# Two-layer cross-attention block with an MLP: first loads over two queues, a woven scale chain, and logits inside the folding of values

## What was changed

Five edits. The context's first two chunks go to the queue of SP and the first key weights to that of ACT. The last two `offset_bias` calls move behind the first low halves of M, and the second scale chain (`m_scale(l, 1)`) is woven between the eight chunks of two low halves. The second tile's logits are issued in the middle of the folding of values instead of ahead of it, with other orders of high halves, low halves and softmax steps on ScalarE and VectorE. The matmul that spreads the constant row over the partitions goes behind the third tile's logits, into the other accumulator. At the start of the MLP the second activation's high and low halves go ahead of the next batch's norm. `tile_top` is cut in two parts, `tile_logits` for one group of heads and `tile_maxima`.

```diff
--- before.py
+++ after.py
@@ -322,8 +322,9 @@
                     sp.wait_ge(s_pv, n)
                 sp.dma_start_transpose(pt_lo[:], ph[:, 1]).then_inc(s_ptlo, 16)
 
-            for h in range(2):
-                sp.dma_start(mreg[:, h, 0:BLK], w_d[0, WK, h]).then_inc(s_wk0[h], 16)
+            for c in range(C // 2):
+                sp.dma_start(cT[:, c, :], ctx_d[:, c * BS:(c + 1) * BS]).then_inc(s_ctx0[c], 16)
+            sp.dma_start(mreg[:, 1, 0:BLK], w_d[0, WK, 1]).then_inc(s_wk0[1], 16)
             load_wk(0, 1)
             load_orow(0)
             load_wq(0, 0)
@@ -540,9 +541,11 @@
                         pool.wait_ge(s_fc2, n - 1)
                     g.tensor_scalar(gh[:, f % 2, 0], g32[:, f % 2], up[:, UP_G:UP_G + 1], 1.0,
                                     ALU.mult, ALU.mult).then_inc(s_ghi, 1)
-                    if more and f % 3 == 0:
+                    if more and f % 3 == 0 and n:
                         rstd_mlp(m)
                     if more and f % 3 == 1:
+                        if n == 1:
+                            rstd_mlp(m)
                         affine_mlp(m)
                     if b == 0 and 8 <= f < 12:
                         add_crow_mlp(f - 8)
@@ -626,7 +629,8 @@
                     act.wait_ge(s_pthi[(n - 1) % 2], 16 * ((n - 1) // 2 + 1))
                 a.activation(ph[:, 0], ls[:, n % 2], ACT.Copy, scale=TOP).then_inc(s_phi, 1)
 
-            for c in range(C):
+            act.dma_start(mreg[:, 0, 0:BLK], w_d[0, WK, 0]).then_inc(s_wk0[0], 16)
+            for c in range(C // 2, C):
                 act.dma_start(cT[:, c, :], ctx_d[:, c * BS:(c + 1) * BS]).then_inc(s_ctx0[c], 16)
             act.dma_start(vec[:], vec_d).then_inc(s_vec, 16)
             for l in range(LAYERS):
@@ -645,20 +649,22 @@
                         rows_hi(base + 1)
 
                 rows_hi(base + 2)
-                exps(base)
                 act.wait_ge(s_vwsc, l + 1)
                 act.wait_ge(s_csum, H * (l + 1))
                 vw_hi(l, 0)
+                exps(base)
                 vw_hi(l, 1)
                 probs_hi(base)
                 vw_hi(l, 2)
+                vw_hi(l, 3)
+                vw_hi(l, 4)
                 exps(base + 1)
-                vw_hi(l, 3)
+                vw_hi(l, 5)
                 rows_hi(base + 3)
-                for j in range(4, J):
-                    vw_hi(l, j)
+                vw_hi(l, 6)
+                vw_hi(l, 7)
                 act.wait_ge(s_crowmm, l + 1)
-                a.activation(crow[:], acc[0][:], ACT.Copy).then_inc(s_crow, 1)
+                a.activation(crow[:], acc[1][:], ACT.Copy).then_inc(s_crow, 1)
                 for i in range(2, T):
                     probs_hi(base + i - 1)
                     exps(base + i)
@@ -751,16 +757,56 @@
                 link(v.tensor_scalar(dn_l[:, grp:grp + 1], dn[:, UP_M + grp:UP_M + grp + 1], QK_SCALE / XTOP, None,
                                      ALU.mult))
 
+            def m_lo_chunk(l, h, c):
+                dve.wait_ge(s_mhi, 2 * (H * l + h) + c // 2 + 1)
+                last = v.scalar_tensor_tensor(m16[:, h, :, c, 1, :],
+                                              pairs[h % 2][:, c * BS:(c + 1) * BS].rearrange("p (b s) -> p b s", b=B),
+                                              msc[:, h // GH, c:c + 1], m16[:, h, :, c, 0, :],
+                                              ALU.mult, ALU.subtract)
+                if c % 2:
+                    last.then_inc(s_mlo, 1)
+
             def m_lo(l, h):
...
+            def mark(instruction):
+                chained[0] += 1
+                instruction.then_inc(s_dve, 1)
+
+            def marked():
+                dve.wait_ge(s_dve, chained[0])
+
+            def m_lo_and_scale(l, h, grp):
+                at = gm_layer(l) + 2 * grp
+                o = l * V_LAYER + V_LNS
+                dn_g, up_g = dn[:, UP_M + grp:UP_M + grp + 1], up[:, UP_M + grp:UP_M + grp + 1]
+                m_lo_chunk(l, h, 0)
+                dve.wait_ge(s_gm, 2 + 3 * l + grp)
+                mark(v.tensor_scalar(bound[:, 0:1], gm[:, at:at + 1], gm[:, at + 1:at + 2], bound[:, 1 + l:2 + l],
+                                     ALU.mult, ALU.mult))
+                m_lo_chunk(l, h, 1)
+                marked()
+                mark(v.tensor_scalar(dn_g.bitcast(U32), bound[:, 0:1].bitcast(U32), EXP_MASK, None, ALU.bitwise_and))
+                m_lo_chunk(l, h, 2)
+                marked()
+                mark(v.tensor_scalar(dn_g, dn_g, 2.0 ** -80, None, ALU.max))
+                m_lo_chunk(l, h, 3)
+                marked()
+                mark(v.reciprocal(up_g, dn_g))
+                m_lo_chunk(l, h + 1, 0)
+                marked()
+                mark(v.tensor_scalar(up_g, up_g, TOP, None, ALU.mult))
+                m_lo_chunk(l, h + 1, 1)
+                marked()
+                v.tensor_scalar(msc[:, grp], vec[:, o:o + C], up_g, None, ALU.mult).then_inc(s_msc, 1)
+                mark(v.tensor_scalar(dn_g, dn_g, 1.0 / TOP, None, ALU.mult))
+                m_lo_chunk(l, h + 1, 2)
+                marked()
+                mark(v.tensor_scalar(dn_l[:, grp:grp + 1], dn_g, QK_SCALE / XTOP, None, ALU.mult))
+                m_lo_chunk(l, h + 1, 3)
+                marked()
+                dve.wait_ge(s_msc, G * l + grp + 1)
 
             def look_mag(l, n):
                 dve.wait_ge(s_look[n % 2], 16 * (FC // 2 * l + n // 2 + 1))
@@ -806,14 +852,21 @@
                                            v16[:, b, j, 0], ALU.mult, ALU.subtract).then_inc(s_vlo, 1)
 
             def tile_top(n):
+                tile_logits(n, 0)
+                tile_logits(n, 1)
+                tile_maxima(n)
...
@@ -873,8 +926,9 @@
                         probs_lo(base - 1)
                         tile_out(base - 2)
                     wq_mag(l, j)
-                    offset_bias(l, 2 * j)
-                    offset_bias(l, 2 * j + 1)
+                    if j < J - 1:
+                        offset_bias(l, 2 * j)
+                        offset_bias(l, 2 * j + 1)
                     k_mag(l, j)
                     if l and j == 3:
                         tile_out(base - 1)
@@ -884,9 +938,13 @@
                         m_scale(l, 0)
                 m_max(l, 1)
                 for h in range(H):
-                    if h == GH - 2:
-                        m_scale(l, 1)
-                    m_lo(l, h)
+                    if h < 2:
+                        m_lo(l, h)
+                        offset_bias(l, H - 2 + h)
+                    elif h == GH - 2:
+                        m_lo_and_scale(l, h, 1)
+                    elif h != GH - 1:
+                        m_lo(l, h)
                     if h % 2:
                         look_mag(l, h // 2)
                 for j in range(J):
@@ -913,25 +971,29 @@
                 v.tensor_reduce(lm[:, at + 2:at + 3], mw[:], AX.X, ALU.max).then_inc(s_lm, 1)
                 norm_rows(base + 2)
                 row_stats(base + 3)
-                tile_top(base)
+                tile_logits(base, 0)
                 dve.wait_ge(s_gm, 4 + 3 * l)
                 link(v.tensor_scalar(bound[:, 0:1], gm[:, at:at + 1], gm[:, at + 1:at + 2], float(K), ALU.mult, ALU.mult))
                 power(bound[:, 0:1], UP_VW)
                 v.tensor_scalar(dn_vw[:], dn[:, UP_VW:UP_VW + 1], 1.0 / TOP, None, ALU.mult).then_inc(s_vwsc, 1)
                 dve.wait_ge(s_vwsc, l + 1)
+                tile_logits(base, 1)
+                tile_maxima(base)
 
                 vw_lo(l, 0)
+                vw_lo(l, 1)
                 tile_sums(base)
-                vw_lo(l, 1)
+                vw_lo(l, 2)
+                vw_lo(l, 3)
+                probs_lo(base)
                 tile_top(base + 1)
-                vw_lo(l, 2)
-                probs_lo(base)
+                vw_lo(l, 4)
                 norm_rows(base + 3)
                 row_stats(base + 4)
-                vw_lo(l, 3)
+                vw_lo(l, 5)
                 tile_sums(base + 1)
-                for j in range(4, J):
-                    vw_lo(l, j)
+                vw_lo(l, 6)
+                vw_lo(l, 7)
                 for i in range(2, T):
                     late = last_layer and i >= 6
                     q = (i - 6) // 2
@@ -995,11 +1057,13 @@
                     n = FC * b + f
                     m = TPB * (b + 1) + f // 3
                     more = b + 1 < B and f < 12
-                    g_lo(n)
+                    if n != 1:
+                        g_lo(n)
                     if n == 0:
                         tile_out(ATT - 1)
                         w_lo(MLP_AHEAD + 1)
                         w_lo(MLP_AHEAD + 2)
+                        g_lo(1)
                     if b and f == 0:
                         batch_out(b - 1)
                     if more and f % 3 == 0:
@@ -1098,6 +1162,7 @@
                 pe.wait_ge(s_pthi[slot], 16 * (n // 2 + 1))
                 if i == 0:
```

(25 more changed lines are left out.)

## What the kernel has to compute

```python
def _cross_attention(q_in, kv_in, wq, bq, wk, bk, wv, bv, wo, bo, bias_k, bias_v):
    qh = (q_in @ wq + bq).reshape(b, q_len, H, K)
    kh = (kv_in @ wk + bk).reshape(b, t, H, K)
    vh = (kv_in @ wv + bv).reshape(b, t, H, K)
    kh = concatenate([kh, broadcast_to(bias_k, (b, 1, H, K))], axis=1)
    vh = concatenate([vh, broadcast_to(bias_v, (b, 1, H, K))], axis=1)
    weights = softmax(einsum('bqhk,bthk->bhqt', qh, kh) / sqrt(K), axis=-1)
    ctx = einsum('bhqt,bthk->bqhk', weights, vh).reshape(b, q_len, H * K)
    return ctx @ wo + bo

def _forward(x, xf, ...):
    x = x + _cross_attention(_layer_norm(x, ln1_scale, ln1_offset), xf, ...)   # layer 1
    x = x + _cross_attention(_layer_norm(x, ln2_scale, ln2_offset), xf, ...)   # layer 2
    h = _layer_norm(x, ln_mlp_scale, ln_mlp_offset)
    return x + gelu(h @ w_fc1 + b_fc1, approximate=False) @ w_fc2 + b_fc2
# x (4, 512, 512), xf (4, 64, 512); H = 16 heads of K = 128, D = 512, F = 2048; all float32
```

## Baseline

| What | Value |
|---|---|
| median of 3 runs | 936.87 us (934.9 to 937.26) |
| profiled execution, its own time | 933.96 us |
| its span | 932.1 us |
| PE (TensorE matmul) busy | 908.1 us, 97% |
| DVE (VectorE) busy | 592.0 us, 64% |
| ACT (ScalarE) busy | 386.5 us, 41% |
| POOL (GpSimd) busy | 373.6 us, 40% |
| granted TensorE clock | 1.0 in the whole span |

### Profiler output for the unedited kernel

The page is one execution under the profiler, slowest core; times in us unless marked ns, Lnnn a source line. Parts: engine busy times, 40 slices in busy tenths (PEclk is TensorE's granted clock), DMA queues, the critical chain, the costliest instruction groups (busy, mean ns, idle before and its releaser), DMA issues.

```text
span 932.1 us, 12065 instructions
## 1 busy us (share of the span) xinstructions
PE 908.1 (97%) x4164; PEld 478.3 (51%) x4164; DVE 592.0 (64%) x987; ACT 386.5 (41%) x1012; POOL 373.6 (40%) x399
## 2 busy tenths in 40 slices
PE   7999989999999999998999999999999999999998
PEld 5888623444445788833444444444444444444443
DVE  4988696877775888868788886667542343232112
ACT  1384385565454176367455555544212111111111
POOL 0086224445541039213446774256545425341111
PEclk9999999999999999999999999999999999999999
DMA  9845251345877625312344486710010101001001
GB/s 325 321 169 171 69 135 34 69 80 113 170 176 218 215 98 176 89 24 29 62 79 96 87 190 165 232 23 12 12 57 12 23 34 32 15 12 46 1 1 45
DMA packets 147521, 91.34 MB, mean 98 GB/s; under 512 B 120450, under 2 KB 121090, under 8 KB 146436
## 3 DMA queue, kind: packets, MB, share of 16 engines
q1 hardware_dynamic: 146740, 89.94, 36.1%
q10 hardware_dynamic: 720, 0.62, 0.2%
HBM read 56.99 MB, written 4.19 MB: 66 GB/s over the span
## 4 chain that ended last, share of the span: by engine, by line
PE 88%; DVE 6%; DMA 2%; POOL 1%; issue 1%; ACT 1%; SPq 0%; ACTq 0%; DVEq 0%; POOLq 0%
PE pair L1089 17%; PE kvp L1124 17%; PE pair L1139 17%; PE acc L1109 16%; PE kvp L1032 12%; PE pair L1052 5%; DVE vreg L805 2%; DMA ls<-ctxT_dram 1%; PE acc L1044 1%; PE kvp L1070 1%; PE pair L1070 1%; PE acc L1070 1%; DVE tot L826 1%; DVE mreg L758 1%; DVE qk_bias L979 0%
## 5 line engine op out<-in xcount | busy, mean ns | idle before, releaser
L979 DVE SCALAR_TENSOR_TENSOR qk_bias<-qk_bias,up 128x512 f16<-128x512 f32 x64 | 73.9, 1155 | 194.3 <-POOL qk_bias L541 194.3
L1139 PE MATMUL pair<-mreg,qk_bias 128*128 128x512 f16 x768 | 176.1, 379 | 2.5 <-DVE qk_bias L979 2.4
L1089 PE MATMUL pair<-mreg,hT 128*128 128x512 f16 x768 | 170.6, 379 | 1.1 <-issue 1.1
L684 ACT ACTIVATE qk_bias<-kvp,vec,dn_f 128x512 f32<-128x512 f32 x64 | 49.8, 778 | 209.5 <-PE kvp L1124 209.2
L1124 PE MATMUL kvp<-mreg,vreg 128*128 128x512 f16 x576 | 132.1, 379 | 0.0
L620 ACT ACTIVATE ls<-ls,ntop 128x64 f32<-128x64 f32 x512 | 125.2, 333 | 0.0
L1139 PEld LDWEIGHTS pair<-mreg,qk_bias 128*128 128x128 f16 x768 | 74.9, 98 | 93.7 <-DVE qk_bias L979 3.8
L1089 PEld LDWEIGHTS pair<-mreg,hT 128*128 128x128 f16 x768 | 75.0, 98 | 92.7 <-issue 2.7
L1109 PE MATMUL acc<-vreg,pt_hi 128*128 128x512 f16 x512 | 115.7, 379 | 0.5 <-DMA pt_hi<-ph 0.5
L541 POOL TENSOR_SCALAR qk_bias<-qk_bias,up 128x512 f16<-128x512 f32 x64 | 45.6, 713 | 166.5 <-ACT qk_bias L684 166.2
L1124 PEld LDWEIGHTS kvp<-mreg,vreg 128*128 128x128 f16 x576 | 56.4, 98 | 68.0
(11 more groups left out here) (103 smaller groups left out, 1188.4 us busy)
## 6 DMA issues: line engine op xcount, KB each, us to landing
vreg<-weights_dram SPq DMA_DIRECT2D x48, 512.0 KB, 6.1
ls<-w_dram SPq DMA_DIRECT2D x32, 256.0 KB, 3.4
mreg<-weights_dram SPq DMA_DIRECT2D x15, 512.0 KB, 5.4
x<-x_dram SPq DMA_DIRECT2D x4, 1024.0 KB, 5.6
vreg<-w_dram SPq DMA_DIRECT2D x4, 1024.0 KB, 5.4
mreg<-w_dram SPq DMA_DIRECT2D x4, 1024.0 KB, 7.0
y_dram<-x SPq DMA_DIRECT2D x16, 256.0 KB, 2.1
ls<-ctxT_dram ACTq DMA_DIRECT2D x4, 128.0 KB, 5.8
```

Of the source, the lines that this page charges most:

```text
L684: a.activation(g32[:, f % 2], kvp[f % 2][:], ACT.Gelu, scale=dn_f[:, 0:1], bias=vec[:, o:o + 1]).then_inc(s_gelu, 1)
L979: v.scalar_tensor_tensor(gh[:, slot, 1], g32[:, slot], up[:, UP_G:UP_G + 1], gh[:, slot, 0], ALU.mult, ALU.subtract).then_inc(s_g, 1)
L1089: last = t_.matmul(pairs[slot][:, grp * BLK:(grp + 1) * BLK], hT[:, slot, half * C + c, :], m16[:, grp * GH:(grp + 1) * GH, b, c, mhalf, : ...
L1139: last = t_.matmul(pairs[q // 2][:, (q % 2) * BLK:(q % 2 + 1) * BLK], gh[:, f % 2, half, q * P:(q + 1) * P], w[:, whalf], start=(f == 0 an ...
```

## On the chip

Change in run time: +1.3%.

The change made the kernel slower: 949.07 us as median (945.07 to 949.6, 4 runs) against 935.88 us (934.43 to 937.26, 4 runs), a ratio of 1.0133 with a 95% interval of 1.0108 to 1.0158. The profiled execution took 949.6 us, with a span of 947.8 us; that of before had 932.1 us.

A forecast was written before the change was run, and what follows sets the result against it. TensorE was taken to bound the kernel, busy 97% of the span. Three closed gaps were to win about 7 us and the folding of values to lose 14, so 936.9 becomes about 943 us, range 931 to 951; slower 0.65.

The forecast's parts named there:

- TensorE bounds the kernel: Whole kernel: TensorE is busy 97% of the span, so the change can only win idle gaps.
- At the start: Start of the kernel, where TensorE waits 7.0 us for the context: about 2.5 us back, an estimate.
- The woven scale chain: Scale chain of the second half, costing 2.3 us over two layers: the weaving hides nearly all of it.
- The MLP's second activation: Start of the MLP: the 2.4 us wait goes, because VectorE makes this activation before the MLP norms.
- The folding: Folding of values: gaps of some 12 us instead of 4; about 7 us lost per layer, 14 in both.
- the walk along the chain: Folding, per layer: TensorE lacks a bank for about 2.4 and 4.7 us, then 3 to 5 behind the second tile's exponentials.

## Afterwards

### Why the prediction was right or wrong

The forecast was 943 us, slower, in a range of 931 to 951; the kernel took 949.07 us. The direction and its cause were right, and the size was short by 6 us. (The forecast's own terms, 936.9 less 7 plus 14, come to 943.9.)

The main cause of the outcome is the new order in the folding of values. Put alone on the kernel before, it took 953.5 us against 935.9; without it, the other edits took 932.6 us. Folding runs through six banks, each set free only after ScalarE's high half and VectorE's low half of the block. When the second tile's logits left their place ahead of the folding, the first tile's softmax lost its cover, and its steps were put between the high halves in ScalarE's stream. There ScalarE waits for sums on VectorE and normalising on GpSimd while high halves that it could make stand behind, and the banks stay full. Moving only the first tile's high probabilities behind the high halves of the next eight blocks took out TensorE's wait of 4.4 us in each layer and brought the time from 949.1 to 939.8 us. The other 7 us, down to 932.6, go with shorter waits of the same kind that stay (2.1, 2.1 and 1.6 us in each layer) and the slower matmuls behind them; that part is argued, since no run took these waits away. The Trainium skill, page "PSUM — Partial Sum Buffer", section "Engine vs sequencer instructions", says that the queues of ScalarE, VectorE and GpSimd are strict FIFO; the trace agrees, with the high halves standing 4.67 us behind the one wait.

Point by point:

- That TensorE bounds the kernel held: it is busy 96% of the span after the change, and the time lost is its idle time and its slower matmuls.
- At the start 2.5 us were forecast from the waits for the context. The first layer's waits there fell from 6.8 to 4.1 us, so that term was right. TensorE reaches M even 5.35 us earlier (33.85 us instead of 39.20), since the keys' matmuls also ran closer together, for a reason that no run shows. M then took 2.3 us longer, and the first tile's logits begin 3.06 us earlier. That this net lies near 2.5 is partly luck.
- The woven scale chain was to hide 2.3 us over both layers. The chain's own waits in the middle of M, 1.2 and 1.1 us, are gone in both. The second layer is 1.0 us shorter for it; in the first, other waits came up. There TensorE reaches M 5.35 us earlier, but VectorE, behind its work on the keys and query weights, begins the first low half of M only 2.9 us earlier (39.54 us instead of 42.44), and TensorE now stands 1.8 us for that low half and 1.1 us for a later one. The step that failed took a gain of one edit as independent of another that shifts the same engines.
- The MLP's second activation was to give 2.4 us. The gap closed, but one of 2.5 us opened in front of the third `fc2` block, and in the profiled execution the matmuls behind it were slow (4.20 us for twelve, with 2.75 for twelve ahead of the gap). From the first `fc2` block to the fifth `fc1` block it took 17.1 us there against 15.5 before; in the kernel with the high probabilities moved, where the same gap had no slow matmuls behind it, 15.6. The third activation stands on ScalarE behind the next batch's normalised tile, and waits 6.45 us for it:

```profile
621.30 2.75 PE L1189 MATMUL kvp<-vreg 128*128 128x512 f16 x12
...
623.07 0.63 ACT L597 ACTIVATE xs<-xh 128x512 f16<-128x512 f32 x1 [6.45 <-POOL xh L452]
623.61 0.76 ACT L690 ACTIVATE qk_bias<-kvp,vec,dn_f 128x512 f32<-128x512 f32 x1
...
626.56 4.20 PE L1204 MATMUL pair<-mreg,qk_bias 128*128 128x512 f16 x12 [2.51 <-DVE qk_bias L1041]
```

  This is the timeline of the kernel after. Before, that wait ran under the first gap. The step that failed was to count a wait as gone without walking on to the next one behind it. With the second activation ahead alone, on the kernel before, the time was 934.2 against 935.9 us, which is not clear of noise. With the third activation also put ahead of that norm the gap was 1.5 us and the time 932.8 us.
- The folding was to lose 14 us over both layers, from waits of 2.4, 4.7 and 3 to 5 us in each. Both layers show 2.1, 4.4 and 2.1 us for banks and 1.6 us in front of the third tile's logits, so the walk along the chain was good to about half a microsecond. The sum made of it was not. It took the idle time from 4 to 12 us per layer, came to 7 us with the row matmul moved out of the folding, and put nothing for slower matmuls. Measured were 4.2 to 10.1 and 10.6 us; the row matmul came back behind the folding with 0.8 and 1.0 us; and the matmuls behind the waits ran slower, by about 3.3 and 2.5 us (TensorE's busy time in the stretch grew by 2.4 and 1.6 us, although the row matmul of about 0.9 us had left it). The loss is 8.3 and 8.0 us, 18.1 in all with the row matmul. So the term that was missing is the clock, and gaps counted too long by 1.5 to 2 us per layer hid part of it. Filling the waits with matmuls whose results nobody reads kept the granted clock at 1.00 and shortened the stretch by 2.5 and 2.3 us; the time was 945.4 us, 3.6 us less by the ratios to before, with intervals that overlap.

So start and chain gave 4.0 us where 4.8 were forecast, the MLP lost 1.6 us in the profiled execution where 2.4 were to be won, and the folding lost 18.1 instead of 14.

### What to carry to other kernels

A step that waits for another engine, put into an in-order stream between two pieces of work that could run, costs its whole wait once the buffers behind it are full: place such a step behind enough of the other work, and walk the chain of buffers before moving the long matmuls that covered it. When a gap is closed, follow the engine to its next wait, since two waits may run at the same time and only the first shows. And on TensorE count a gap as longer than its idle time when matmuls behind it are slow in the trace.

### What the runs showed of the hardware

The granted clock falls behind some waits and not behind others. Stretches of the first layer's folding in the kernel after (start and end; length; busy us of PE, PEld, DVE, ACT, POOL; granted clock, DMA share, GB/s):

```profile
116.00:118.00 2.00, 2.00 (x10) 0.70 (x12) 2.00 (x4) 0.79 (x2) 0.00 (x0) 1.00 0.85 203
...
120.00:124.00 4.00, 0.06 (x2) 0.06 (x3) 0.87 (x2) 2.53 (x4) 1.44 (x1) 1.00 0.08 19
124.00:126.00 2.00, 2.00 (x6) 0.57 (x8) 2.00 (x4) 1.41 (x3) 0.00 (x0) 0.58 0.56 105
126.00:128.00 2.00, 2.00 (x7) 0.38 (x4) 0.52 (x1) 0.67 (x2) 0.00 (x0) 0.57 0.00 0
128.00:130.00 2.00, 2.00 (x11) 0.88 (x9) 1.95 (x3) 1.17 (x3) 0.00 (x0) 1.00 0.02 4
...
144.00:146.00 2.00, 2.00 (x10) 0.60 (x8) 2.00 (x4) 1.57 (x3) 0.92 (x1) 0.70 0.04 8
146.00:148.00 2.00, 2.00 (x8) 0.66 (x6) 1.93 (x5) 1.81 (x4) 1.75 (x4) 0.50 0.31 56
```

Behind the wait of 4.4 us the clock is at its lower level, 1.2 GHz, for most of four microseconds (0.58 and 0.57 as means over stretches that hold some of either level), and then back at 2.4 GHz. The wait of 2.06 us before it, which ended at 115.92 us, had no fall behind it (1.00), while a later one of the same length, which ended at 143.60, had one (0.70, then 0.50). In the MLP the clock was 0.50 from 626.56 to 628 us behind a wait of 2.51 us, and 1.00 from 607 to 611 us around the end of one of 2.35 us in the kernel before; with only the high probabilities moved, a wait of 2.51 us in the MLP had full-speed matmuls behind it, twelve in 2.76 us. The same kernel's executions lie at mean clocks of 0.989 to 0.996. With the waits filled by matmuls the clock stayed at 1.00 in the folding of both layers. The Trainium skill, page "TensorE: Matmul & The Clock Gate", section "HAM oscillation — how this bites in real kernels", tells of a kernel in which the waits for data between groups of matmuls let the clock fall, so that each group starts slow. The trace agrees for the wait of 4.4 us, with eight matmuls in 3.35 us behind it that took 1.89 us elsewhere, and not for every wait, as the rows above show.
